# Negations of h's prefixes on GpSimd, and six rows of h's sum on ScalarE, in the steps with tile peaks

## The chip, the cores and the metric

The kernel is one program on all 8 NeuronCores of one Trainium2 chip. Every core runs the same instructions on its own 16 of the 128 sequences (and, for three scales that need all data, on all 128), and no core waits for another. The time is device microseconds of the slowest core. Before the change the median of three runs was 499.91 us (499.62 to 500.5).

## The reference, cut to what matters

A recurrence over 32 time steps, then a quantised feed-forward on its states:

```
xw = einsum('ntd,dh->nth', x, Wx) + b
h[t] = tanh(xw[t] + h[t-1] @ Wh)                    # 128 sequences, 128 features, 32 steps
ffn(h):  hq = act_qdq(h)                            # scale = max|.| / 32767 over the whole tensor
         up, gate = act_qdq(hq @ W_up'), act_qdq(hq @ W_gate')
         sig = fixed_qdq_u16(sigmoid(gate))
         o = act_qdq(act_qdq(gate * sig) * up)
         return o @ W_down'
out = x + ffn(h)
```

The recurrence with these large weights is chaotic, so the kernel computes the first 11 steps with every product and every rounding step of a chain of fused multiply-adds reproduced, and the rest in plain arithmetic.

## The kernel before, in words

**Exact steps.** `EXACT` = 11 steps (t = 0 to 10), `OWN` = 16 sequences ("rows") per core. A step multiplies the state h by Wh, and beside it the input x of the next step by Wx (c = H or X). Each product is built in the same way. TensorE makes, from diagonal matrices of the input's pieces (`h_diag`, `x_diag`), sums rounded to a grid (`grid_products`); ScalarE copies them out (`copy_grid`, L517); VectorE scans them into prefixes (`prefix_sums`, L747, two halves of eight rows); TensorE adds the low products; ScalarE copies these (`copy_low`, L524). In `h_links` and `x_links` each of the 16 rows then holds 383 values: low part, prefix and the negated prefix of each link in turn. The sum over a row is the row's matrix product.

**Who negates and who sums.** For x, GpSimd negates the prefixes (`negate`, L347 to L352) and ScalarE sums, one row per instruction with `accum_out` (`fold_x`, L540 to L550). For h, ScalarE negates (L533 to L538), and VectorE sums with two reduces of eight rows (`fold_h`, L752 to L757).

**The order in each engine's program is written out by hand; each runs it in order, and semaphores tie them together.** In step t:

- VectorE (L951 to L971): scan of half of x's links, `h_diag` in two halves (L954, L955, when TensorE has made `h_quarters`, L481), scan of the other half of x, two scans of h, side work (`early_side`, `late_side`), `fold_h` twice, `add_bias` when all x rows are summed, then `tanh(t)`, a chain of some forty short instructions that ends in the new state and its split (`h_split`, L741).
- ScalarE (L627 to L654): copies of h's grid sums with some x rows between, four copies of h's low sums with a negation of h after each pair (L634 to L637), two copies of the next x (L639), x rows 4 to 7 (L641), x rows 8 to 15 (L644), then side work in slots between copies for the next x.
- TensorE (L475 to L508): quarters of h (L479 to L483), h's grid and low products, then the next x's products with side work in the slots between. A side product has two banks, and waits until ScalarE has copied the one before the last (L439).
- GpSimd (L361 to L372): negation of x's first half, a wait for both prefixes of h, negation of x's second half, in step 3 the all-reduce of a peak, `x_diagonal(t + 2)`, in step 8 the all-reduce of the peaks of up and gate (`share`, L354 to L357, which waits for `peak_ready`).

**Side work.** Steps 0 to 2 carry the plain recurrence of all 128 sequences; step 3 the weights; steps 4 to 7 have 12 tiles each (L431 to L441, copied by ScalarE at L583), whose peaks VectorE takes one step later, in steps 5 to 8, with two reduces of 3072 values (`tile_peak`, L907 to L914). `step_tiles(t)` is 12 for t = 4 to 7 and 0 otherwise. In step 8 VectorE also makes the scales of up and gate (`scale_products`, L916 to L922) after `fold_h`, when GpSimd's all-reduce has ended; the gate tiles of steps 8 to 10 on ScalarE (L591) need them. After step 10 comes `feed_forward`, which the change doesn't touch.

Of the kernel before, what the change touches and what calls it, by code (L numbers as in the profile page):

```python
# [20 lines left out]
ACT = mybir.ActivationFunctionType  # L21
# [6 lines left out]
OWN = P // CORES  # L28
G = 4
# [5 lines left out]
CHAIN = 3 * P  # L35
# [20 lines left out]
def exact_and_plain(nc, inp, shared):  # L56
# [5 lines left out]
    with ExitStack() as ctx:  # L62
# [6 lines left out]
        def sem(name):  # L69
            return ctx.enter_context(nc.semaphore(name))  # L70

        X, H = 0, 1
# [21 lines left out]
        def step_tiles(t):  # L94

            if not 0 <= t - FIRST_TILE_STEP < TILE_STEPS:
                return 0
            return min(TILES_PER_STEP, TILES - TILES_PER_STEP * (t - FIRST_TILE_STEP))
# [68 lines left out]
        links = [shared["x_links"][:, :].rearrange("p (n a) -> p n a", a=CHAIN), sb("h_links", [P, OWN, CHAIN])]  # L167
# [49 lines left out]
        x_made_odd = sem("x_made_odd")  # L217
        negated = [sem("x_negated"), sem("h_negated")]
        x_rows_summed, xw_ready = sem("x_rows_summed"), sem("xw_ready")
        tail_op = sem("tail_op")  # L220
        z_ready, plain_ready = sem("z_ready"), sem("plain_ready")
        side_op = sem("side_op")
# [57 lines left out]

        X_BANKS = 2
        HALVES = ((0, 1), (2, 3))

        ROWS_BESIDE_GRID = (0, 0, 1, 2, 4)
        X_ORDER = ((1, HALVES[0]), (0, HALVES[1]), (1, HALVES[1]))
        PARTS = 2
        def row_parts(n):
            return [slice(i * OWN // n, (i + 1) * OWN // n) for i in range(n)]
# [28 lines left out]
        @block.gpsimd  # L317
        def _(pool):
            nc.gpsimd.memset(ident[:, :], 0.0).then_inc(ident_zero, 1)
            pool.wait_ge(ident_zero, 1)  # L320
            nc.gpsimd.affine_select(out=ident[:, :], in_=ident[:, :], compare_op=ALU.not_equal, fill=1.0,
                                    base=0, pattern=[[-1, P]], channel_multiplier=1).then_inc(ident_ready, 1)


            for st in (st_hh, st_ll, st_hl):
                nc.gpsimd.memset(f(st[X][:, :, :]), 0.0).then_inc(zeroed, 1)
            nc.gpsimd.memset(f(ones[:, :]), 1.0).then_inc(biases_ready, 1)
            for bias, value in ((bias_in, GRID_BIAS), (bias_out, -GRID_BIAS)):
                nc.gpsimd.memset(f(bias[:, :]), 0.0).then_inc(bias_zeroed, 1)
            pool.wait_ge(bias_zeroed, 2)  # L330
            for bias, value in ((bias_in, GRID_BIAS), (bias_out, -GRID_BIAS)):
                nc.gpsimd.memset(f(bias[0:1, :]), value).then_inc(biases_ready, 1)
            for st in (st_hh, st_ll, st_hl):
                nc.gpsimd.memset(f(st[H][:, :, :]), 0.0).then_inc(zeroed, 1)
            nc.gpsimd.memset(f(select[:, :, :, :]), 0.0).then_inc(zeroed, 1)
            nc.gpsimd.memset(keep[:, :, :], 1.0).then_inc(keep_set, 1)
            nc.gpsimd.memset(factor[:, :, :, :], 1.0).then_inc(zeroed, 1)
            pool.wait_ge(keep_set, 1)
            nc.gpsimd.memset(keep[:, :, 0:1], 0.0).then_inc(zeroed, 1)

            def x_diagonal(u):

                if u > 1:
                    pool.wait_ge(low_sums[X], G * (u - 1))
                spread(nc.gpsimd, X, u, f(x_piece[:, :, u, :]), slice(0, OWN)).then_inc(x_diag_ready, 1)

            def negate(c, u, i):  # L347

                pool.wait_ge(prefix_ready[c], PARTS * u + i + 1)
                rows = row_parts(PARTS)[i]  # L350
                nc.gpsimd.tensor_scalar(minus_slots(c)[:, rows, 0:P - 1], prefix_slots(c)[:, rows, 0:P - 1], -1.0, 1.0,  # L351
                                        ALU.mult, ALU.mult).then_inc(negated[c], 1)  # L352

            def share(i, w, n):  # L354
                pool.wait_ge(peak_ready, n)
                nc.gpsimd.partition_all_reduce(peak_all[:, i:i + w], peak[:, i:i + w], P,
                                               bass.bass_isa.ReduceOp.absmax).then_inc(peak_shared, 1)  # L357


            pool.wait_ge(x_ready, 4)  # L360
            for t in range(EXACT):  # L361
                negate(X, t, 0)
                pool.wait_ge(prefix_ready[H], PARTS * (t + 1))
                negate(X, t, 1)
                if t == TOKENS_STEP:
                    share(HS, 1, 1)
                if t == 0:
                    x_diagonal(1)
                if t + 2 < EXACT:
                    x_diagonal(t + 2)  # L370
                if t == PEAK_STEP:
                    share(UP, 2, 2)  # L372
# [138 lines left out]
        def _(act):  # L511
# [21 lines left out]
            def negate(c, u, i):  # L533

                act.wait_ge(prefix_ready[c], PARTS * u + i + 1)
                rows = row_parts(PARTS)[i]
                nc.scalar.mul(minus_slots(c)[:, rows, 0:P - 1], prefix_slots(c)[:, rows, 0:P - 1], -1.0) \  # L537
                    .then_inc(negated[c], 1)  # L538

            def fold_x(u, first, end):  # L540

                if u and first == 0 and end:
                    act.wait_ge(xw_ready, u)
                parts = PARTS * u + -(-end * PARTS // OWN)
                if first < end:
                    act.wait_ge(x_made_odd, parts)
                    act.wait_ge(negated[X], parts)
                for n in range(first, end):
                    row = links[X][:, n, 0:CHAIN - 1]
                    nc.scalar.activation(row, row, ACT.Copy, accum_out=sums[X][:, n:n + 1]).then_inc(x_rows_summed, 1)  # L550

            def x_grid(u, g):
                copy_grid(X, x_prod[:, g % X_BANKS, :], g, u)

# [72 lines left out]
            for t in range(EXACT):  # L627
                more_x = t + 1 < EXACT
                side_work(t, 0)
                for g in range(G):  # L630
                    copy_grid(H, h_prod[:, g, :], g, t)
                    fold_x(t, ROWS_BESIDE_GRID[g], ROWS_BESIDE_GRID[g + 1])
                side_work(t, GRID_SLOT)
                for i, half in enumerate(HALVES):  # L634
                    for g in half:
                        copy_low(H, h_prod[:, g, :], g, t)
                    negate(H, t, i)  # L637
                if more_x:
                    for g in HALVES[0]:  # L639
                        x_grid(t + 1, g)  # L640
                fold_x(t, ROWS_BESIDE_GRID[-1], OWN // 2)  # L641
                slot = GRID_SLOT + 1
                side_work(t, slot)
                fold_x(t, OWN // 2, OWN)  # L644
                for part, half in X_ORDER:
                    for g in half:
                        slot += 1
                        side_work(t, slot)
                        if more_x:
                            (x_low if part else x_grid)(t + 1, g)  # L650
                    if more_x and part:
                        make_x_odd(t + 1, HALVES.index(half))
                for slot in range(slot + 1, SLOTS_PER_STEP):
                    side_work(t, slot)  # L654
# [4 lines left out]
        def _(dve):  # L659
# [16 lines left out]
            def after(n):  # L676
                dve.wait_ge(tail_op, n)
# [74 lines left out]
            def fold_h(u, i):  # L752

                rows = row_parts(PARTS)[i]
                dve.wait_ge(low_copied[H], G * u + PAIR * (i + 1))
                dve.wait_ge(negated[H], PARTS * u + i + 1)
                return v.tensor_reduce(sums[H][:, rows], links[H][:, rows, 0:CHAIN - 1], AX.X, ALU.add)  # L757
# [193 lines left out]
            for t in range(EXACT):  # L951
                prefix_sums(X, t, 0)
                dve.wait_ge(quarters_ready, t + 1)
                spread(v, H, t, h_quarters[:, :, first_rows], first_rows).then_inc(h_diag_ready, 1)  # L954
                spread(v, H, t, h_quarters[:, :, late_rows], late_rows).then_inc(h_late_diag_ready, 1)  # L955
                prefix_sums(X, t, 1)
                for i in range(PARTS):
                    prefix_sums(H, t, i)
                early_side(t)
                late_side(t)  # L960

                for i in range(PARTS):
                    folded = op(fold_h(t, i))
                if t == TOKENS_STEP:
                    scale_states()
                if t == PEAK_STEP:
                    scale_products()
                add_bias(t)
                dve.wait_ge(xw_ready, t + 1)
                after(folded)  # L970
                tanh(t)  # L971


# [327 lines left out]
```

## Time and profile before

| | |
|---|---|
| median of 3 runs | 499.91 us (499.62 to 500.5) |
| profiled execution | 498.76 us; slowest core 6, span 497.0 us; cores 491.8 to 497.0 |
| busy, share of the span | VectorE 432.9 us (87%), ScalarE 383.5 (77%), TensorE 324.4 (65%), GpSimd 83.2 (17%) |
| negation of h on ScalarE, L537 | 22, mean 1615 ns |
| negation of x on GpSimd, L351 | 22, mean 1607 ns |
| reduce of eight rows of h on VectorE, L757 | 22, mean 3334 ns |
| one x row on ScalarE, L550 | 176, mean 537 ns, and its accumulator read, mean 215 ns |
| `x_diagonal` on GpSimd, L261 | 10, mean 3915 ns |

All rows are of core 6, the slowest. In the trace's names PE is TensorE, DVE VectorE, ACT ScalarE and POOL GpSimd. A row of a view in order of time has: start in us from the span's start, duration in us (of all instructions merged in the row), engine, line, operation, out<-in with shapes, number of instructions, and in brackets the idle time of the engine before it and what ended it. Instructions of one engine overlap a little at their ends, so the distance between two starts (the pitch) is shorter than the duration. "issue" as releaser is time in which the engine waited for nothing that the profile shows. Idle time of an engine matters only where another waits for what it does next.

### The profile page before, as it was taken

The numbers are of one execution on the slowest core, as the hardware profiler recorded it, in microseconds if no ns is written. First come the engines' busy times: TensorE is split into PE (matmuls) and PEld (weight loads), VectorE is DVE, ScalarE is ACT, GpSimd is POOL, SyncE is SP. The second block draws the span as 40 slices with busy tenths as digits, with TensorE's granted clock in tenths as the row PEclk, the third lists the DMA queues.
The fourth block names the chain that finished last, engine by engine and source line by source line (L and its number), as shares of the span: only waits on it lengthen the run. The fifth ranks groups of instructions, "written<-read, shape, count | busy, mean of one in ns | idle before, by whom it ended". The sixth has DMA issues, their size and how long they took to land. (4 is left out here: it accounts for less than half of the span.)

```text
span 497.0 us, 4568 instructions; the slowest of 8 cores (491.8 to 497.0 us)
## 1 busy us (share of the span) xinstructions
PE 324.4 (65%) x1417; PEld 234.6 (47%) x1417; DVE 432.9 (87%) x652; ACT 383.5 (77%) x771; POOL 83.2 (17%) x57
## 2 busy tenths in 40 slices
PE   0284686684775494983974975866876914689933
PEld 0273575574664372561552552554553701356413
DVE  0999479889998999999899899899997786697996
ACT  1096849869769869898898998898698997674860
POOL 0417014014011314022031130140110110000000
PEclk9996579688777565996996995985887976576966
DMA  8200000000000000000000000000000000000000
GB/s 230 95 1 1 1 0 1 0 1 1 1 1 0 0 1 1 1 0 0 2 1 0 1 1 1 1 0 0 1 1 1 1 0 0 22 0 0 1 0 22
DMA packets 2041, 4.86 MB, mean 10 GB/s; under 512 B 480, under 2 KB 1120, under 8 KB 1888
## 3 DMA queue, kind: packets, MB, share of 16 engines
q1 hardware_dynamic: 2016, 4.56, 3.2%
q8 instruction: 11, 0.18, 0.1%
q14 instruction: 14, 0.11, 0.1%
HBM read 4.30 MB, written 0.26 MB: 9 GB/s over the span
## 5 line engine op out<-in xcount | busy, mean ns | idle before, releaser
L550 ACT ACTIVATE x_links<-x_links 128x383 f32<-128x383 f32 x176 | 90.0, 537 | 0.0
L351 POOL TENSOR_SCALAR x_links<-x_links 128x1016 f32<-128x1016 f32 x22 | 35.3, 1607 | 289.4 <-DVE x_links L747 196.7
L757 DVE TENSOR_REDUCE h_sums<-h_links 128x8 f32<-128x3064 f32 x22 | 72.5, 3334 | 1.5 <-ACT h_links L537 1.4
L440 PE MATMUL side<-hs_all,wT 128*128 128x512 f32 x96 | 54.6, 691 | 28.2 <-ACT gate L583 21.5
L394 PE MATMUL x_prod<-x_diag,st_hh 128*128 128x256 f32 x88 | 40.8, 463 | 20.1 <-ACT x_grid_part L517 20.1
L747 DVE TENSOR_TENSOR_SCAN x_links<-keep,x_grid_part 128x1024 f32<-128x1024 f32 x22 | 50.3, 2285 | 0.0
L380 PE MATMUL x_prod<-ones,bias_in 128*128 128x512 f32 x44 | 26.4, 601 | 36.2 <-DVE st_hl L706 21.4
L747 DVE TENSOR_TENSOR_SCAN h_links<-keep,h_grid_part 128x1024 f32<-128x1024 f32 x22 | 48.9, 2267 | 0.0
L517 ACT ACTIVATE x_grid_part<-x_prod 128x512 f32<-128x512 f32 x44 | 25.4, 609 | 28.4 <-PE x_prod L387 28.4
L524 ACT COPY x_links<-x_prod 128x512 f32<-128x512 f32 x44 | 37.5, 863 | 8.9 <-PE x_prod L394 8.2
L530 ACT ACTIVATE x_links<-x_links 128x512 int8<-128x512 uint8 x22 | 42.7, 1941 | 0.7
L261 POOL TENSOR_TENSOR x_diag<-mask,x_piece 128x2048 fp32r<-128x2048 f32 x10 | 39.1, 3915 | 6.8 <-issue 6.8
L583 ACT ACTIVATE gate<-side,scale 128x512 f32<-128x512 f32 x48 | 33.0, 706 | 9.3 <-PE side L440 8.9
L448 PE MATMUL side<-hs_all,wT 128*128 128x512 f32 x48 | 28.5, 720 | 17.1 <-ACT gate L591 17.1
L440 PEld LDWEIGHTS side<-hs_all,wT 128*128 128x128 f32 x96 | 19.1, 218 | 43.2 <-ACT gate L583 27.6
L550 ACT ACTIVATION_READ_ACCUMULATOR x_links<-x_links 128x1 f32 x176 | 37.9, 215 | 0.0
L517 ACT ACTIVATE h_grid_part<-h_prod 128x512 f32<-128x512 f32 x44 | 25.6, 597 | 15.7 <-PE h_prod L387 15.6
L261 DVE TENSOR_TENSOR h_diag<-mask,h_prod 128x1024 fp32r<-128x1024 f32 x22 | 25.8, 1214 | 12.6 <-PE h_prod L481 12.6
L394 PEld LDWEIGHTS x_prod<-x_diag,st_hh 128*128 128x128 f32 x88 | 21.3, 242 | 30.7 <-ACT x_grid_part L517 24.8
L415 PE MATMUL side<-hs_all,wx 128*128 128x128 f32 x64 | 17.6, 365 | 27.9 <-ACT hs_all L561 27.8
L537 ACT ACTIVATE h_links<-h_links 128x1016 f32<-128x1016 f32 x22 | 35.5, 1615 | 0.0
L524 ACT COPY h_links<-h_prod 128x512 f32<-128x512 f32 x44 | 34.3, 871 | 0.0
(189 smaller groups left out, 951.8 us busy)
## 6 DMA issues: line engine op xcount, KB each, us to landing
hs_all<-in_xT_all SPq DMA_DIRECT2D x1, 2048.0 KB, 11.1
gate<-in_w_ffn SPq DMA_DIRECT2D x1, 576.0 KB, 12.2
gate<-in_x_rep SPq DMA_DIRECT2D x1, 352.0 KB, 3.7
gate<-in_wx_rep SPq DMA_DIRECT2D x1, 256.0 KB, 3.5
gate<-in_wh_rep SPq DMA_DIRECT2D x1, 256.0 KB, 5.4
xT_own<-in_xT_own SPq DMA_DIRECT2D x1, 256.0 KB, 12.3
x_own<-in_x_own SPq DMA_DIRECT2D x1, 256.0 KB, 3.3
out<-x_own SPq DMA_DIRECT2D x2, 128.0 KB, 1.9
```

The source lines that it names most:

```text
L261: return engine.tensor_tensor(diagonal(c, u)[:, :, rows, :], mask[:, :].unsqueeze(1).unsqueeze(1).broadcast_to(shape), quarters.unsqueeze( ...
L351: nc.gpsimd.tensor_scalar(minus_slots(c)[:, rows, 0:P - 1], prefix_slots(c)[:, rows, 0:P - 1], -1.0, 1.0, ALU.mult, ALU.mult).then_inc(neg ...
L394: last = nc.tensor.matmul(out[:, s], st[c][:, g, :], diagonals(c, u, g, b), start=False, stop=(st is st_ll), skip_group_check=True)
L440: nc.tensor.matmul(side[n % SIDE_BANKS][:, :], wT[:, j, m, :], token_chunk(c), start=True, stop=True).then_inc(y_ready, 1)
L517: nc.scalar.mul(bank_slots(grid_part[c], g), groups(bank), -1.0).then_inc(grid_copied[c], 1)
L524: nc.scalar.copy(bank_slots(low_slots(c), g), groups(bank)).then_inc(low_copied[c], 1)
L530: nc.scalar.activation(x_last_bytes(I8)[:, rows, late_links], x_last_bytes(U8)[:, rows, late_links], ACT.Copy, scale=-128.0).then_inc(x_ma ...
L537: nc.scalar.mul(minus_slots(c)[:, rows, 0:P - 1], prefix_slots(c)[:, rows, 0:P - 1], -1.0) \
L550: nc.scalar.activation(row, row, ACT.Copy, accum_out=sums[X][:, n:n + 1]).then_inc(x_rows_summed, 1)
L583: nc.scalar.activation(y_stage[:, i, :], side[n % SIDE_BANKS][:, :], ACT.Abs, scale=scale[:, HS:HS + 1]) \
L747: v.tensor_tensor_scan(links[c][:, rows, :].rearrange("p n (k a) -> p (n k) a", a=3)[:, :, 1], keep[:, :, :].rearrange("p n k -> p (n k)") ...
L757: return v.tensor_reduce(sums[H][:, rows], links[H][:, rows, 0:CHAIN - 1], AX.X, ALU.add)
```

## The change

In steps whose predecessor has tiles (t = 5, 6, 7, 8), GpSimd makes both negations of h's prefixes, after its wait for h's prefixes and ahead of the negation of x's second half; ScalarE doesn't make them. In the same steps VectorE's second reduce covers rows 8 and 9 only, and ScalarE sums rows 10 to 15 of h, one instruction a row, between x rows 4 to 7 and x rows 8 to 15. The tanh waits for these sums.

```diff
+        h_rows_summed = sem("h_rows_summed")
...
+        def h_rows_on_scalar(t):
+            return 6 if step_tiles(t - 1) else 0
...
             for t in range(EXACT):
                 negate(X, t, 0)
                 pool.wait_ge(prefix_ready[H], PARTS * (t + 1))
+                if step_tiles(t - 1):
+                    for i in range(PARTS):
+                        negate(H, t, i)
                 negate(X, t, 1)
...
+            def fold_h(u):
+
+                rows = h_rows_on_scalar(u)
+                if rows:
+                    act.wait_ge(low_copied[H], G * (u + 1))
+                    act.wait_ge(negated[H], PARTS * (u + 1))
+                for n in range(OWN - rows, OWN):
+                    row = links[H][:, n, 0:CHAIN - 1]
+                    nc.scalar.activation(row, row, ACT.Copy, accum_out=sums[H][:, n:n + 1]).then_inc(h_rows_summed, 1)
...
                     for g in half:
                         copy_low(H, h_prod[:, g, :], g, t)
-                    negate(H, t, i)
+                    if not step_tiles(t - 1):
+                        negate(H, t, i)
...
                 fold_x(t, ROWS_BESIDE_GRID[-1], OWN // 2)
+                fold_h(t)
...
                 rows = row_parts(PARTS)[i]
+                if i:
+                    rows = slice(rows.start, OWN - h_rows_on_scalar(u))
                 dve.wait_ge(low_copied[H], G * u + PAIR * (i + 1))
...
                 after(folded)
+                if h_rows_on_scalar(t):
+                    dve.wait_ge(h_rows_summed, sum(h_rows_on_scalar(u) for u in range(t + 1)))
                 tanh(t)
```

## Rows read from the trace of the kernel before

**Rows 1.** Stretches: length, busy PE, PEld, DVE, ACT, POOL (instructions), granted clock, DMA, GB/s.

```profile
245.20:281.20 36.00, 26.29 (x112) 17.06 (x111) 34.17 (x52) 32.25 (x64) 6.76 (x3) 0.86 0.00 1
...
232.40:234.40 2.00, 1.98 (x3) 0.94 (x4) 2.00 (x1) 1.29 (x2) 0.00 (x0) 0.50 0.00 0
```

**Rows 2.** VectorE in order of time, ends of steps 5, 7 and 8.

```profile
245.14 0.18 DVE L741 TENSOR_TENSOR h_split<-hs_own,h_split 128x16 fp32r<-128x16 f32 x1
...
248.90 2.35 DVE L261 TENSOR_TENSOR h_diag<-mask,h_prod 128x1024 fp32r<-128x1024 f32 x2 [1.38 <-PE h_prod L481]
...
320.87 2.35 DVE L261 TENSOR_TENSOR h_diag<-mask,h_prod 128x1024 fp32r<-128x1024 f32 x2 [1.16 <-PE h_prod L481]
...
356.04 2.33 DVE L261 TENSOR_TENSOR h_diag<-mask,h_prod 128x1024 fp32r<-128x1024 f32 x2
```

**Rows 3.** TensorE in order of time, steps 5 and 8.

```profile
232.42 3.78 PE L440 MATMUL side<-hs_all,wT 128*128 128x512 f32 x4 [6.10 <-ACT gate L583]
...
247.05 1.02 PE L440 MATMUL side<-hs_all,wT 128*128 128x512 f32 x2
247.51 1.35 PE L481 MATMUL h_prod<-h_split,select 128*128 128x16 f32 x8
...
353.97 1.06 PE L481 MATMUL h_prod<-h_split,select 128*128 128x16 f32 x8 [0.74 <-DVE h_split L741]
```

**Rows 4.** ScalarE in order of time, step 5.

```profile
220.35 1.62 ACT L537 ACTIVATE h_links<-h_links 128x1016 f32<-128x1016 f32 x1
221.86 1.54 ACT L524 COPY h_links<-h_prod 128x512 f32<-128x512 f32 x2
223.22 1.61 ACT L537 ACTIVATE h_links<-h_links 128x1016 f32<-128x1016 f32 x1
224.67 1.10 ACT L517 ACTIVATE x_grid_part<-x_prod 128x512 f32<-128x512 f32 x2
...
227.65 0.54 ACT L550 ACTIVATE x_links<-x_links 128x383 f32<-128x383 f32 x1
...
231.68 1.27 ACT L583 ACTIVATE gate<-side,scale 128x512 f32<-128x512 f32 x2
```

**Rows 5.** GpSimd in order of time, step 5.

```profile
221.95 1.60 POOL L351 TENSOR_SCALAR x_links<-x_links 128x1016 f32<-128x1016 f32 x1 [7.97 <-DVE h_links L747]
223.47 3.66 POOL L261 TENSOR_TENSOR x_diag<-mask,x_piece 128x2048 fp32r<-128x2048 f32 x1
```

**Rows 6.** VectorE in order of time, middle of step 5.

```profile
217.42 4.45 DVE L747 TENSOR_TENSOR_SCAN h_links<-keep,h_grid_part 128x1024 f32<-128x1024 f32 x2
221.78 6.58 DVE L914 TENSOR_REDUCE y_amax<-gate 128x1 f32<-128x3072 f32 x2
228.29 6.58 DVE L757 TENSOR_REDUCE h_sums<-h_links 128x8 f32<-128x3064 f32 x2
```

**Rows 7.** One line, L351: instructions, ns min/median/max, first and last start.

```profile
L351 POOL TENSOR_SCALAR x_links<-x_links x22: 1559/1598/1932, 31.5 to 399.9; 128x1016 f32<-128x1016 f32 x22
```

**Rows 8.** GpSimd in order of time, steps 3 and 8.

```profile
157.20 0.41 POOL L356 PARTITION_ALL_REDUCE peak_all<-peak  x1 [5.79 <-issue]
...
331.38 3.67 POOL L261 TENSOR_TENSOR x_diag<-mask,x_piece 128x2048 fp32r<-128x2048 f32 x1
341.35 0.37 POOL L356 PARTITION_ALL_REDUCE peak_all<-peak  x1 [6.30 <-issue]
```

**Rows 9.** VectorE in order of time, step 8.

```profile
336.32 0.16 DVE L948 TENSOR_REDUCE peak<-y_amax 128x2 f32<-128x8 f32 x1
...
342.92 0.16 DVE L920 TENSOR_SCALAR scale<-peak_all 128x2 f32<-128x2 f32 x1
```

**Rows 10.** All engines in order of time, step 3.

```profile
164.44 4.14 POOL L261 TENSOR_TENSOR x_diag<-mask,x_piece 128x2048 fp32r<-128x2048 f32 x1 [6.83 <-issue]
...
165.06 3.94 DVE L805 TENSOR_TENSOR terms<-v_split,sq_split 128x352 f32<-128x352 f32 x1
```

**Rows 11.** One line, L805: as Rows 7.

```profile
L805 DVE TENSOR_TENSOR terms<-v_split,sq_split x22: 539/572/3943, 60.0 to 413.5; 128x352 f32<-128x352 f32 x22
```

## The prediction

> **What bounds the kernel now.** I read the traces in the order of the exact steps, since the diff acts in four of them: t = 5, 6, 7 and 8, the steps that follow a step with tiles. The view of stretches says that both VectorE and ScalarE are nearly full there: step 6 lasts 36.0 us, with VectorE busy for 34.2 and ScalarE for 32.3 [rows 1]. Busy shares can't tell which of the two sets the step's length, so I went to the hand-over between steps. VectorE finishes the new state (h_split, 245.14 + 0.18 = 245.32 us), scans half of x's links in the meantime, and then sits idle for 1.38 us until TensorE has the quarters, at 248.90; the two steps behind it wait for the same thing, the last for 1.16 us [rows 2]. TensorE shows why: its eight matmuls for the quarters begin at 247.51, right behind a side tile at 247.05 and 2.2 us after h_split was there [rows 3]. TensorE works in order, its side tiles wait for banks that ScalarE empties, and in step 5 it had waited 6.10 us for ScalarE before it could go on at 232.42 [rows 3]. So at the ends of steps 5, 6 and 7 the late path is ScalarE's instruction stream, and VectorE has room: 1.2 us or more of visible idle, 2.2 us counted at h_split.
>
> The end of step 8 is the other way round. TensorE waits 0.74 us for h_split there [rows 3], and h_diag at 356.04 has no idle before it [rows 2]. VectorE's stream sets that end.
>
> **ScalarE's part in steps 5 to 7.** Two negations go. They take the stretches 220.35 to 221.86 and 223.22 to 224.67, so 1.51 + 1.45 = 2.96 us [rows 4]. Six rows of h are added, in the same form as the x rows: eight of those take from 227.65 to 231.68, 0.504 us each with the accumulator read inside [rows 4], so 6 x 0.504 = 3.02 us. Without any overlap a row would cost 0.537 + 0.215 = 0.75 us by the page's two groups of this line (in the table above), which would add 1.5 us; none would be free, since each is a pass over 383 elements. I take 0.504, as that is the pitch of the very same loop. By itself the exchange costs +0.06 us, that is nothing. ScalarE is not relieved.
>
> **The wait that is added.** The h rows wait for negated[H], which now comes from GpSimd. ScalarE would reach them at 227.65 - 2.96 = 224.69 us. GpSimd starts its work behind h's second prefix at 221.95, and a negation has a pitch of 1.52 us (221.95 to 223.47) and a duration of 1.60 [rows 5]; VectorE's scans of h ended at 217.42 + 4.45 = 221.87 [rows 6], so a hand-over is 0.08 us. The second negation of h is done at 221.95 + 1.52 + 1.60 = 225.07, and ScalarE goes on at 225.15, 0.46 us late. A negation of h on GpSimd isn't in the trace; that of x has the same shape, so I take its row, whose 22 instructions lie between 1.56 and 1.93 us [rows 7], with 1.93 as the far end (+0.7 us for two) and the end of no wait at all below (-0.46). Queued behind the waiting instruction are the last eight x rows, the tiles and the copies of x's banks on ScalarE, behind those TensorE's side tiles and quarters, and behind these VectorE's h_diag: all of the late path. x's second half is negated later too, at about 226.7 us, but its rows start only at 228.17. So ScalarE's remaining stream moves by 0.46 + 0.06 = 0.52 us a step, and three steps give 3 x 0.52 = +1.6 us.
>
> **VectorE's part.** The second reduce of h shrinks from eight rows to two. The pair of reduces takes 6.58 us, one 3.33 [rows 6]; in proportion to the rows the second is 0.83, so 2.4 us go. Its ends are no gain and all of 3.3 us. In steps 5 to 7 this is off the late path: h_split comes 2.4 us sooner, and VectorE waits 2.4 + 0.5 us longer for the quarters. The wait for h_rows_summed costs nothing: those rows are done at 228.2, the reduces at 228.29 + 3.25 + 0.83 = 232.4. x's rows end 0.5 us after 231.68, about there too. No DMA and no instruction of SyncE is touched.
>
> **Step 8.** Here the 2.4 us would be worth something, up to the 0.74 us by which TensorE is early, less 0.5 for ScalarE's new wait. But VectorE must also have the peaks of the tiles from GpSimd (scale_products, L920), and they come later. GpSimd's queue is: the negations, x_diagonal(10), then the all-reduce. x_diagonal ended at 331.38 + 3.67 = 335.05, the peak was ready at 336.32 + 0.16 = 336.48, and the all-reduce began only at 341.35, after 6.30 us in which the profile shows no instruction and no releaser; the earlier one, in step 3, had 5.79 us before it [rows 8, 9]. So changing over to this operation costs GpSimd some 6 us, and the gap counts from the end of the operation ahead. The two negations of h push x_diagonal, and with it the gap, back by 2 x 1.52 = 3.04 us. The all-reduce then starts at 344.39 and ends at 344.76, and L920 runs at about 344.8, where it ran at 342.92 [rows 9], right behind the reduces; VectorE itself would be there at 340.5. This is +1.9 us on the stream that sets the end of step 8. If the gap is that of step 3, it is 338.09 + 5.79 + 0.37 + 0.08 = 344.33, +1.4; if it is the time from the peak on (336.48 to 341.35, 4.87 us), 343.4, +0.5; if it vanished, VectorE would be free at 340.5 and the end would come 0.74 - 0.5 = 0.2 us sooner. I take +1.9, from the same step's row. ScalarE's gate tiles wait for the same instruction and so move by at most as much.
>
> The Trainium skill, page GPSIMD Engine Reference, section 2.1 Instruction dispatch, has about 6 us (5.95) for the first call to newly loaded code of GpSimd, with no instruction visible. By its figure the term would be an estimated +1.6; the trace's two gaps, 5.79 and 6.30, stand on both sides of it [rows 8].
>
> **A collision that I price but don't expect.** In step 3 x_diagonal runs on GpSimd from 164.44 for 4.14 us, and a two-operand VectorE instruction that started at 165.06 took 3.94 us and ended within 0.5 us of it [rows 10]; the median of this line is 0.57 [rows 11]. So an x_diagonal that reached into the tanh chain would cost about 3.4 us a step. With the change it ends in step 5 at 223.47 + 3.66 + 3.04 = 230.2, and the chain's first such instruction comes at 232.4 or later: 2.2 us to spare. The Trainium skill, page SBUF — State Buffer, section SBUF: two separate sides, says that GpSimd and VectorE operations with two SBUF inputs lock each other out for a whole instruction; by that rule a reduce, with one input, isn't held, and the trace agrees, as the pair of reduces beside x_diagonal (221.78) takes the same 6.58 us as the next pair without it [rows 6].
>
> **The sum.** 1.6 + 1.9 = +3.5 us. After step 8 all engines start anew from h_diag, so nothing gives it back. The profiled execution took 498.76 us (span 497.0 and 1.8 around it) and would take 502.2; the median shown is 1.15 us higher, 499.91, so I forecast 503.4. TensorE's clock adds scatter: it stands at 1.2 GHz (0.50) when the tiles go on at 232.42 after the wait of 6.10 us, and ScalarE is busy for only 1.29 of these 2.00 us, as it waits for them [rows 1, 3]. So a rise that comes sooner or later moves a step by a few tenths. TensorE's wait now begins some 3 us sooner, since x's first two banks are copied sooner, which doesn't help it.
>
> **Rivals.**
> - *VectorE sets the pace.* Its busy time is the larger (34.2 of 36.0) [rows 1]. Then each step loses 2.4 us, 9.7 in all: 490.2 us. It decides if TensorE reaches the quarters before h_split in spite of its side work, as it does in step 8. Against it stand the three waits of VectorE for TensorE [rows 2]. A part of it (ScalarE's stream shorter than I think, by more than the 0.5) would end near 498.
> - *It evens out.* ScalarE's wait hides in waits for TensorE that it has anyway, and GpSimd's gap counts from the peak: 0 to 0.5 + 0.4 us, so about 500.5. For it: ScalarE idles 3.7 us in a step of 36 [rows 1]. Against it: those gaps are TensorE's answer to ScalarE's own copies, so they move along.
> - *It is worse.* GpSimd's negations take 1.9 us, or the low clock lasts longer, or x_diagonal meets the tanh chain: +0.7 to +3.4 a step; with 0.7 to 1 in each it is 506. For it: one negation of 1.93 us is there [rows 7].
> - *It does nothing of the kind* (negations or rows not moved) has no room: the code moves them by the step number alone.
>
> **Chances.** Forecast, +1.5 to +5.3 us (501.4 to 505.2): 0.68. VectorE's pace, whole or in part: 0.12. Even: 0.12. Worse: 0.08, of which 0.03 for the collision. What can be told from no change is 0.2%, 1.0 us. Faster 0.12, same 0.12, slower 0.76. The range runs from 500.0, to take in most of the even case, to 506.0, half of the worse one: 0.68 + 0.10 + 0.04.
>
> **What the new profile would show.** Right: VectorE idle before h_diag in steps 6, 7 and 8 at about 4 us (1.38 + 2.4 + 0.5); steps 5 to 7 longer by some 0.5 us each; a ScalarE wait of about 0.5 us ahead of the first h row; an idle VectorE of about 4 us ahead of L920 until GpSimd's all-reduce, which starts some 3 us later in its step. Wrong: h_diag following h_split without idle in steps 6 to 8 and each step shorter; or L920 right behind the reduces; or a step whose length changes where its ScalarE wait doesn't.

## The result

The changed kernel takes 503.31 us (median of 4 runs, 502.79 to 503.62), against 500.0 us for the kernel before in the same set (499.62 to 500.5): a ratio of 1.0064, with a 95% interval of 1.0047 to 1.0082. It is 3.3 us slower. The forecast was 503.4. Each ratio in this document is taken over all runs outside the chip's slower second state, and so differs a little from the quotient of two medians.

The profile after, its sums of busy time by engine:

```profile
span 501.0 us, 4620 instructions; the slowest of 8 cores (497.7 to 501.0 us)
## 1 busy us (share of the span) xinstructions
PE 321.0 (64%) x1417; PEld 233.0 (47%) x1417; DVE 423.1 (84%) x652; ACT 384.3 (77%) x811; POOL 94.9 (19%) x65
```

VectorE is relieved by 9.8 us (432.9 to 423.1), which is four times the 2.4 us of the reduces; GpSimd has 11.7 us more; ScalarE stays where it was (383.5 to 384.3). None of the 9.8 us arrives in the time. Where they go stands in VectorE's rows at the hand-overs of steps 5, 6 and 7, and in step 8 (the profile after, core 7, VectorE in order of time; columns as in [rows 2]):

```profile
249.93 2.35 DVE L262 TENSOR_TENSOR h_diag<-mask,h_prod 128x1024 fp32r<-128x1024 f32 x2 [4.14 <-PE h_prod L488]
...
286.75 2.35 DVE L262 TENSOR_TENSOR h_diag<-mask,h_prod 128x1024 fp32r<-128x1024 f32 x2 [4.71 <-PE h_prod L488]
...
323.55 2.35 DVE L262 TENSOR_TENSOR h_diag<-mask,h_prod 128x1024 fp32r<-128x1024 f32 x2 [4.68 <-PE h_prod L488]
...
339.00 0.16 DVE L969 TENSOR_REDUCE peak<-y_amax 128x2 f32<-128x8 f32 x1
...
347.08 0.17 DVE L941 TENSOR_SCALAR scale<-peak_all 128x2 f32<-128x2 f32 x1 [3.80 <-POOL peak_all L360]
```

The idle time ahead of `h_diag` was 1.2 to 1.7 us [rows 2] and is 4.1 to 4.7: the saved 2.4 us and more are waited away for TensorE's quarters. In step 8 VectorE sits 3.80 us ahead of `scale_products`, where it had no idle [rows 9].

ScalarE in step 5 of the same profile. It is through with x row 7 at about 225.43 (224.93 plus the pitch of 0.504) and starts the first h row at 225.90, 0.47 us later; the view calls 0.31 of it idle. In all cores and in all four steps this wait is 0.43 to 0.50 us. The six h rows and eight x rows then run at the old pitch, up to the tile at 232.98:

```profile
224.93 0.57 ACT L557 ACTIVATE x_links<-x_links 128x383 f32<-128x383 f32 x1
...
225.90 0.52 ACT L567 ACTIVATE h_links<-h_links 128x383 f32<-128x383 f32 x1 [0.31 <-POOL h_links L355]
...
228.44 0.51 ACT L567 ACTIVATE h_links<-h_links 128x383 f32<-128x383 f32 x1
...
232.98 1.24 ACT L600 ACTIVATE gate<-side,scale 128x512 f32<-128x512 f32 x2
```

And GpSimd in steps 5 and 8, whose rows before were [rows 5, 8]: two negations of h ahead of that of x, and in step 8 the all-reduce 5.90 us after the end of x_diagonal:

```profile
222.68 3.13 POOL L355 TENSOR_SCALAR h_links<-h_links 128x1016 f32<-128x1016 f32 x2 [8.01 <-DVE h_links L766]
225.74 1.59 POOL L355 TENSOR_SCALAR x_links<-x_links 128x1016 f32<-128x1016 f32 x1
...
337.11 3.67 POOL L262 TENSOR_TENSOR x_diag<-mask,x_piece 128x2048 fp32r<-128x2048 f32 x1
346.68 0.37 POOL L360 PARTITION_ALL_REDUCE peak_all<-peak  x1 [5.90 <-issue]
```

**Steps by length.** For each core I took the distance from one `h_diag` start to the next in its trace; the table has the median of the eight cores, in us, for all kernels of this study. Where two kernels have the same program in a step from 5 to 8, their medians agree within 0.1 us (changed kernel and e1, e5 and e7, e8 and e9); the runs' times resolve about 1 us. Step 9 resolves less: only e7 and e9 change it, and over the others it lies between 33.9 and 35.4.

| kernel | step 5 | 6 | 7 | 8 | 9 | time, us | ratio (95%) |
|---|---|---|---|---|---|---|---|
| before | 35.86 | 36.28 | 35.64 | 35.17 | 34.83 | 500.0 | |
| after | 36.22 | 36.82 | 36.82 | 36.60 | 34.93 | 503.31 | 1.0064 (1.0047 to 1.0082) |
| e1 x_diagonal(10) early | 36.29 | 36.80 | 36.80 | 34.22 | 33.86 | 499.58 | 0.9995 (0.9978 to 1.0011) |
| e2 negations alone | 34.95 | 34.57 | 35.05 | 36.59 | 35.21 | 498.32 | 0.9974 (0.9957 to 0.9992) |
| e3 rows alone | 39.10 | 38.40 | 39.26 | 35.44 | 34.52 | 508.86 | 1.0181 (1.0155 to 1.0206) |
| e4 x first | 35.97 | 36.36 | 35.67 | 36.62 | 35.42 | 501.82 | 1.0040 (1.0017 to 1.0063) |
| e5 two rows | 34.35 | 34.33 | 34.36 | 36.66 | 34.92 | 496.20 | 0.9917 (0.9889 to 0.9944) |
| e6 no rows | 34.45 | 34.43 | 34.44 | 38.10 | 35.35 | 498.35 | 0.9965 (0.9945 to 0.9985) |
| e7 all steps | 34.38 | 34.36 | 34.34 | 36.63 | 33.46 | 494.21 | 0.9875 (0.9845 to 0.9904) |
| e8 step 8 as before | 34.34 | 34.30 | 34.27 | 34.39 | 34.14 | 494.45 | 0.9878 (0.9842 to 0.9915) |
| e9 more steps | 34.34 | 34.31 | 34.28 | 34.39 | 32.92 | 488.62 | 0.9773 (0.9739 to 0.9808) |

e1 to e4 ran beside runs of the kernel before of 499.78 us, e5 to e7 of 500.14, e8 and e9 of 499.86. From before to after, steps 5, 6 and 7 are 0.36, 0.54 and 1.18 us longer, step 8 is 1.43 longer and step 9 0.10, which is within its scatter: 3.6 us together.

### The profile page after: what moved, and what is told of

It is laid out like the page before. It is cut to its first block and busy times, and to the rows that moved or that the text cites. A ratio compares the mean times of both kernels' runs of the same rounds, so it can differ in the third digit from the quotient of the medians.

```text
span 501.0 us, 4620 instructions; the slowest of 8 cores (497.7 to 501.0 us)
## 1 busy us (share of the span) xinstructions
PE 321.0 (64%) x1417; PEld 233.0 (47%) x1417; DVE 423.1 (84%) x652; ACT 384.3 (77%) x811; POOL 94.9 (19%) x65
## 3 DMA queue, kind: packets, MB, share of 16 engines
q1 hardware_dynamic: 2016, 4.56, 3.2%
## 5 line engine op out<-in xcount | busy, mean ns | idle before, releaser
L778 DVE TENSOR_REDUCE h_sums<-h_links 128x8 f32<-128x3064 f32 (+1 forms) x22 | 62.9, 2899 | 1.5 <-ACT h_links L544 1.4
L447 PEld LDWEIGHTS side<-hs_all,wT 128*128 128x128 f32 x96 | 19.3, 220 | 53.4 <-ACT gate L600 37.9
L1081 PE MATMUL y<-hs_all,wT 128*128 128x512 f32 x48 | 32.6, 784 | 0.0
L387 PEld LDWEIGHTS x_prod<-ones,bias_in 128*128 128x128 f32 x44 | 9.8, 222 | 45.0 <-DVE st_hl L725 21.5
## 6 DMA issues: line engine op xcount, KB each, us to landing
hs_all<-in_xT_all SPq DMA_DIRECT2D x1, 2048.0 KB, 11.7
```

The lines of the kernel that those rows point to most:

```text
L387: nc.tensor.matmul(out, bias_in[:, :], ones[:, :], start=True, stop=False)
L447: nc.tensor.matmul(side[n % SIDE_BANKS][:, :], wT[:, j, m, :], token_chunk(c), start=True, stop=True).then_inc(y_ready, 1)
L1081: nc.tensor.matmul(y[n % Y][:, :], wT[:, 0, m, :], tokens[:, s], start=True, stop=True) \
```

## The experiments

**e1: the all-reduce's place in GpSimd's queue.** All edits of this study are made in the changed kernel.

```diff
                 negate(X, t, 0)
+                if t == PEAK_STEP:
+                    x_diagonal(t + 2)
...
-                if t + 2 < EXACT:
+                if t + 2 < EXACT and t != PEAK_STEP:
                     x_diagonal(t + 2)
```

> The changed kernel, with one thing moved: in step 8 GpSimd makes x_diagonal(10) right after negating x's first half, and not ahead of the all-reduce of the peaks. Theory (the 1.4 us that step 8 became longer are GpSimd's: two more negations in its queue ahead of the all-reduce): the all-reduce starts some 3.6 us sooner, VectorE finds its result there after the reduces, and step 8 (h_diag to h_diag) falls from a median of 36.6 us to about 35.2 or a little less; the kernel comes to 501.6, +1.6 against before. Rival (step 8 is longer because ScalarE sums six rows of h and waits for GpSimd there too): step 8 stays at 36.6 and the kernel at 503.3.

Measured: 499.58 us, and step 8 at 34.22. GpSimd in step 8 of e1 (core 2):

```profile
321.67 3.65 POOL L262 TENSOR_TENSOR x_diag<-mask,x_piece 128x2048 fp32r<-128x2048 f32 x1 [1.35 <-PE x_prod L406]
...
342.76 0.37 POOL L363 PARTITION_ALL_REDUCE peak_all<-peak  x1 [5.80 <-issue]
```

VectorE in the same step of e1:

```profile
325.54 2.28 DVE L771 TENSOR_TENSOR_SCAN x_links<-keep,x_grid_part 128x1024 f32<-128x1024 f32 x1
...
338.81 4.20 DVE L783 TENSOR_REDUCE h_sums<-h_links 128x8 f32<-128x3064 f32 x2
...
343.16 0.17 DVE L946 TENSOR_SCALAR scale<-peak_all 128x2 f32<-128x2 f32 x1
```

The all-reduce is there almost as VectorE gets through its reduces. The rows of h and ScalarE's wait for GpSimd are still in this kernel, so the rival falls: step 8's cost is GpSimd's queue. The step even ends 0.95 us earlier than in the kernel before, which I had not expected (35.2). The reason is a slack that I had read too small. The 0.74 us by which TensorE was early [rows 3] is counted at h_split, but between h_split and `h_diag` VectorE still had a scan of 2.28 us to do, which covers TensorE's quarters. In the kernel before, TensorE could have served the next `h_diag` about 2 us sooner: its last side tiles of step 8 begin 30.48 us after the step's `h_diag`, the quarters can begin 1.31 us behind them (as in e3) and `h_diag` 1.39 us after these (as in e1), which makes 33.2 us against 35.17 (an estimate; core 6). In e1 itself those tiles begin 31.56 us after the step's `h_diag` (core 2), since ScalarE comes later there and TensorE's clock rose 6.1 us after TensorE went on, for 5.2 in the kernel before; so the step took 34.2 and not 33.2. Step 9 became 1.0 us shorter as well. Why stays open: with the same program it lies between 34.1 and 35.4 in the other kernels.

**e2 and e3: each half alone.** e2:

```diff
         def h_rows_on_scalar(t):
-            return 6 if step_tiles(t - 1) else 0
+            return 0
```

e3, at both places where the negations are made:

```diff
-                if step_tiles(t - 1):
-                    for i in range(PARTS):
-                        negate(H, t, i)
...
-                    if not step_tiles(t - 1):
-                        negate(H, t, i)
+                    negate(H, t, i)
```

> Half of the change: GpSimd negates h's prefixes in steps 5 to 8, as in the changed kernel, but VectorE still sums all 16 rows of h. Theory (steps 5 to 7 are set by ScalarE's stream): it loses 2.96 us of negations a step, but then waits some 2.1 us for the second negation of x, which GpSimd now makes third; steps 5 to 7 become about 0.9 us shorter than before each, step 8 1.4 longer: 500.0 - 2.7 + 1.4 = 498.7. Rival (VectorE sets the pace): VectorE's work is that of before, so steps 5 to 7 keep their lengths and the kernel comes to 501.4.

> The other half: ScalarE sums six rows of h in steps 5 to 8, and still makes both negations of h itself. Theory: ScalarE's stream is 6 x 0.504 = 3.0 us longer in each of steps 5 to 7, and in step 8 3.0 less the 0.74 us by which it was early: 500.0 + 9.1 + 2.3 = 511.4; VectorE's idle ahead of h_diag grows to 1.4 + 2.4 + 3.0 = 6.8 us. Rival (VectorE sets the pace): 2.4 us a step are gained, 490.3.

Measured: e2 498.32 us, steps 5 to 7 shorter by 0.9, 1.7 and 0.6, step 8 longer by 1.42; e3 508.86 us, steps 5 to 7 longer by 3.2, 2.1 and 3.6, 9.0 in all against 9.1 expected. VectorE's work is that of before in e2 and is 2.4 us a step less in e3, and yet the steps shrink in e2 and grow in e3: both rivals fall, and steps 5 to 7 follow ScalarE's stream. Step 8 of e2 is that of the changed kernel (36.59 for 36.60) although VectorE sums all rows in it, so there the six rows bought nothing. The 6.8 us of idle time that I expected in VectorE in e3 are there, but in two places: 3.7 to 4.7 us ahead of `h_diag`, and 2.4 ahead of `add_bias`, where VectorE waits for the x rows, which ScalarE sums later. The limit on e2's gain in step 5 is in ScalarE's row of step 5, the wait for the second negation of x behind the two of h:

```profile
227.01 0.52 ACT L560 ACTIVATE x_links<-x_links 128x383 f32<-128x383 f32 x1 [1.85 <-POOL x_links L358]
```

VectorE's own pace is near as well: its idle time ahead of the next `h_diag` is 0.8 us or less in every core of e2, and in step 6 it is nothing in five of the eight.

In step 8 of e3 I expected +2.3 us and got +0.27. The slack of 2 us that I had taken for 0.74 explains this in part: TensorE goes on 3.0 us later there, which would leave +1.0. The rest goes with TensorE's clock. In six cores of e3 it rose 3.5 us after TensorE went on, and the step took 35.4 to 35.5 us; in the other two it rose after 5.1 and 5.7 us, as late as in most cores of the kernel before (4.8 to 5.2 in seven of them), and the step took 36.3 and 36.5.

**e4: the wait taken away by order.**

```diff
+                negate(X, t, 1)
                 if step_tiles(t - 1):
                     for i in range(PARTS):
                         negate(H, t, i)
-                negate(X, t, 1)
...
-                fold_h(t)
                 slot = GRID_SLOT + 1
                 side_work(t, slot)
                 fold_x(t, OWN // 2, OWN)
+                fold_h(t)
```

> The changed kernel with the wait taken away by order: GpSimd negates x's second half ahead of h's halves, and ScalarE sums x rows 8 to 15 ahead of the six rows of h. Theory (ScalarE's wait of 0.46 us for GpSimd is what makes steps 5 to 7 longer, its exchange of work being even): the wait is gone, steps 5 to 7 fall by 0.46 us each against the changed kernel and step 8 stays: 503.3 - 1.4 = 501.9. Rival (TensorE's clock, low for longer after its longer wait of 9.5 instead of 6.1 us, makes them longer): steps 5 to 7 stay near 36.2, 36.8 and 36.8 us, and the kernel at 503.3.

Measured: 501.82 us. Steps 5 to 7 are 35.97, 36.36 and 35.67, within 0.11 us of those of the kernel before, and step 8 stays at 36.62. ScalarE now goes from the last x row to the first h row at the plain pitch, and TensorE still waits far longer than the 6.10 us of before [rows 3] (e4, core 0, step 5). ScalarE:

```profile
228.07 0.54 ACT L560 ACTIVATE x_links<-x_links 128x383 f32<-128x383 f32 x1
...
228.58 0.54 ACT L570 ACTIVATE h_links<-h_links 128x383 f32<-128x383 f32 x1
```

TensorE:

```profile
232.36 3.78 PE L450 MATMUL side<-hs_all,wT 128*128 128x512 f32 x4 [9.06 <-ACT gate L603]
```

So the longer wait of TensorE isn't what made the steps longer; ScalarE's wait is. But taking it away gave 1.9 us over the three steps, not 3 x 0.46 = 1.4. The surplus is in step 7. TensorE's clock in the kernel before and in the changed one (stretches of step 7 on core 7, columns as in [rows 1]); first the kernel before:

```profile
304.60:306.50 1.90, 1.89 (x3) 0.85 (x4) 1.90 (x1) 1.27 (x2) 0.00 (x0) 0.50 0.00 0
...
308.30:309.90 1.60, 1.60 (x10) 1.12 (x9) 1.57 (x7) 1.52 (x2) 0.00 (x0) 1.00 0.00 0
```

Then the changed kernel:

```profile
306.80:308.30 1.50, 1.50 (x2) 0.82 (x3) 1.43 (x10) 1.23 (x2) 0.00 (x0) 0.50 0.00 0
308.30:310.00 1.70, 1.70 (x4) 0.68 (x2) 1.70 (x7) 0.69 (x1) 0.00 (x0) 0.50 0.00 0
310.00:311.60 1.60, 1.60 (x7) 1.24 (x6) 1.57 (x5) 0.69 (x1) 0.00 (x0) 0.50 0.00 0
311.60:313.00 1.40, 1.40 (x5) 0.65 (x4) 1.37 (x3) 1.09 (x2) 0.00 (x0) 0.68 0.00 0
```

Before, TensorE went on at 304.6 at 1.2 GHz (0.50) and was at 2.4 GHz from 308.3 on, 3.7 us later; after, it went on at 306.8 and was still at 1.2 GHz at 311.6, 4.8 us later. ScalarE's stretch from the first tile copy to `make_x_odd`, its instruction behind the next copies of x's low sums, lasts 6.17 us there before and 6.71 after.

The other cores say the same. ScalarE's first tile copy lies 18.7 us behind the step's `h_diag` in the kernel before, 19.3 in the changed kernel and 18.8 in e4, within 0.1 us in all cores and in all three steps. So the change adds the same 0.6 us everywhere, and what differs between steps is when the clock rises after TensorE goes on. In step 7 of the kernel before that is after 2.9 to 3.6 us in seven cores, and their steps last 35.4 to 35.7 us. In core 3 it is 5.5 us, with nothing changed in the program, and its step lasts 36.3:

```profile
299.70:305.20 5.50, 5.48 (x11) 3.13 (x12) 5.36 (x17) 3.04 (x5) 0.00 (x0) 0.50 0.00 0
```

In the changed kernel it is 4.7 to 5.7 us in all eight cores (36.7 to 36.8 us), in e4 2.9 to 3.4 us in seven (35.4 to 35.7 us) and 5.0 in one (36.4 us). So the surplus of step 7 goes with the clock's later rise, from core to core as from kernel to kernel. Why the clock rose later isn't shown, as no run moved it alone.

**e5 and e6: how much work each engine should have.** Both have e1's and e4's edits; e5 has two rows of h on ScalarE in place of six, e6 none:

```diff
-            return 6 if step_tiles(t - 1) else 0
+            return 2 if step_tiles(t - 1) else 0
```

> The changed kernel with both orders mended (x's second half negated first and its rows summed first; x_diagonal(10) early in step 8) and with two rows of h on ScalarE in place of six. Theory: a step is the longer of two streams. VectorE's floor is 34.57 us less 0.417 a row (34.57 is 35.95 - 1.38, 36.25 - 1.68 and 35.72 - 1.16 in the kernel before), ScalarE's is its 36.0 less 2.96 plus 0.504 a row. At two rows these are 33.7 and 34.05, so steps 5 to 7 fall to about 34.05 us each, 5.9 below before, and step 8, set by VectorE, to 34.3: 493.2 in all. Rival (what counted in the changed kernel was only the wait and the queue, ScalarE's amount of work not): steps 5 to 7 return to their lengths before, 499.5 in all.

> As the run with two rows, but with no row of h on ScalarE, so that it only loses its 2.96 us. Theory: VectorE's floor of 34.57 us sets steps 5 to 7 (ScalarE's stream is 33.0), 4.3 below before, VectorE has no idle time ahead of h_diag, and step 8 stays at 35.2: 495.5. Rival (ScalarE's stream still sets the pace, shorter by all of its 2.96 us): steps of 33.0, 491.

Measured: e5 496.20 us, e6 498.35. Steps 5 to 7 are as the two streams say: 34.35 us in e5 (34.05 expected), and 34.44 in e6 (34.57 expected), where VectorE has no idle time ahead of `h_diag` in any core. Both rivals fall. Step 8 was a miss in both, 36.66 and 38.10 for expected 34.3 and 35.2. The cause is in two rows of step 8 of e5 (core 5), one of GpSimd:

```profile
318.44 3.65 POOL L262 TENSOR_TENSOR x_diag<-mask,x_piece 128x2048 fp32r<-128x2048 f32 x1
```

and one of VectorE:

```profile
319.69 4.56 DVE L771 TENSOR_TENSOR_SCAN x_links<-keep,x_grid_part 128x1024 f32<-128x1024 f32 x1
```

The scan takes 4.56 us where it takes 2.28 otherwise. x_diagonal ends at 318.44 + 3.65 = 322.09, and the scan ends 2.16 us later, at 324.25: it was held until then. GpSimd's queue isn't the cause here, since in no core of e5 or e6 did VectorE wait for the all-reduce (e5, core 5):

```profile
335.22 5.80 DVE L783 TENSOR_REDUCE h_sums<-h_links 128x8 f32<-128x3064 f32 x2
340.94 0.16 DVE L946 TENSOR_SCALAR scale<-peak_all 128x2 f32<-128x2 f32 x1
```

This is the collision that the prediction priced for the tanh chain, at another place, and I hadn't looked for it when I wrote e1. In e1 it just doesn't happen, since `h_diag` waits so long for TensorE that x_diagonal is through at 325.32, 0.2 us ahead of the scan at 325.54.

**e7: all steps.** e5, and GpSimd negates h in the other steps too (ScalarE in none):

```diff
-                negate(X, t, 1)
-                if step_tiles(t - 1):
-                    for i in range(PARTS):
-                        negate(H, t, i)
+                if step_tiles(t - 1):
+                    negate(X, t, 1)
+                for i in range(PARTS):
+                    negate(H, t, i)
+                if not step_tiles(t - 1):
+                    negate(X, t, 1)
```

> As the run with two rows, and GpSimd negates h's prefixes in the other seven steps too, there ahead of the negation of x's second half, as VectorE's reduces follow the scans at once. Theory: in steps 0, 1, 2, 3, 4, 9 and 10 VectorE waits for x rows or h's negation on ScalarE (15.4 and 1.4 us over five steps), so most of them become 1 to 2 us shorter: about 8 us below the run with two rows, 485. Rival (GpSimd's later x_diagonal collides with the tanh chain, at up to 3.4 us a step, or VectorE waits for GpSimd's first negation, 1.7 us a step): no gain against the run with two rows, or a loss of up to 10 us.

Measured: 494.21 us, 2.0 us below e5, where 8 were expected. Steps 1, 2, 4 and 9 are 1.9, 2.2, 1.2 and 1.4 us shorter than in the kernel before, but step 0 is 2.7 longer and step 3 1.1 longer. So theory and rival both hold in part: most steps gain, and GpSimd's longer queue takes much of it back. In step 0 x_diagonal(1), which step 0 itself needs, starts 3.0 us later. In step 3 VectorE waits 2.6 to 3.1 us for the all-reduce; in the kernel before it had no such wait, and 1.7 us (0.6 in two cores) ahead of `add_bias` instead. Then a scan of the tanh chain that takes 1.26 us elsewhere is caught by x_diagonal. That is no new loss, as the kernel before loses as much to another instruction of the chain in that step [rows 10] (e7, core 2):

```profile
162.74 0.15 DVE L925 TENSOR_SCALAR scale<-peak_all 128x1 f32<-128x1 f32 x1 [2.77 <-POOL peak_all L363]
...
169.64 4.69 DVE L845 TENSOR_TENSOR_SCAN fma<-factor,addend 128x528 f32<-128x528 f32 x1
```

**e8 and e9: the versions that follow.** e8 is e5 with x_diagonal(10) in its old place and h's negations of step 8 on ScalarE; e9 adds the negations on GpSimd in steps 1, 2, 4, 9 and 10 (in e7's order).

```diff
+        def h_negated_on_pool(t):                 # e8 has the bracket alone
+            return t in (1, 2, 4, 9, 10) or (step_tiles(t - 1) and t != PEAK_STEP)
```

> As the run with two rows, but in step 8 ScalarE makes h's negations as in the kernel before, and x_diagonal(10) is back in its old place. Theory (step 8 of the run with two rows was long because GpSimd's x_diagonal held VectorE's scan of x for 2.3 us): the scan takes 2.28 us again, and GpSimd's queue ahead of the all-reduce is that of before, so step 8 is VectorE's 35.2 less the 0.83 us of two rows: 34.4, against 36.66; steps 5 to 7 stay at 34.35. 2.3 us below the run with two rows, 0.987 of before, 493.7. Rival (step 8 is long because of GpSimd's later all-reduce or ScalarE's rows of h): step 8 stays above 36.

> As the run before it in this set, with h's negations on GpSimd also in steps 1, 2, 4, 9 and 10 (not 0 and 3, which became 2.9 and 1.0 us longer when all steps were changed), there ahead of the negation of x's second half. Theory (ScalarE's stream of x rows sets those steps too, and GpSimd has the time): steps 1, 2, 4 and 9 fall by the 1.7, 2.1, 1.5 and 1.4 us that they fell in the run with all steps, 10 by about 1, 7.7 in all: 0.972 of before, 486. Rival (those gains were only steps 0 and 3 handing their loss on): no more than 2 us below the run before it.

Measured: e8 494.45 us (493.7 expected), step 8 at 34.39 as expected; the scan of x is back at 2.28 us and `scale_products` follows the reduces. e8 takes back the collision and the longer queue at once; that it was the collision that held e5 is read from e5's rows above (e8, core 5):

```profile
319.33 2.28 DVE L769 TENSOR_TENSOR_SCAN x_links<-keep,x_grid_part 128x1024 f32<-128x1024 f32 x1
...
338.31 0.16 DVE L944 TENSOR_SCALAR scale<-peak_all 128x2 f32<-128x2 f32 x1
```

e9 takes 488.62 us, 2.3% less than before (interval 1.9 to 2.6%), where 486 was expected: steps 1 and 2 fell by 1.9 and 2.2 us and step 9 by 1.9, step 4 did not (35.72 for 35.66). Its cores lie between 34.8 and 37.5 us in step 4, and between 35.1 and 37.1 in the kernel before. Why e7 gained in that step and e9 did not stays open.

## Why the prediction was right, point by point

- *What bounds the steps.* Right. Steps 5 to 7 are ScalarE's stream (e2, e3, and e6, where it ceases to be), the end of step 8 is VectorE's. VectorE's idle ahead of `h_diag`, forecast at about 4 us, is 4.1 to 4.7. The 2.2 us "counted at h_split" for steps 5 to 7 and the 0.74 us for step 8 were the wrong measures of slack: in the first VectorE's scan hides part of it (the visible 1.2 to 1.7 us are about what e6 gave back), in the second it adds to it (about 2 us).
- *The even exchange on ScalarE.* Right: its busy time changed by 0.8 us in four steps, the h rows run at a pitch of 0.51, and e4 without the wait has the steps of before within 0.11 us.
- *The added wait.* The wait itself is 0.47 us, for 0.46 worked out, and ScalarE's first tile copy comes 0.6 us later in each step, for 0.52. The term was mis-sized all the same: 2.1 us over three steps for 1.6, since in step 7 the later start also met a longer stretch at 1.2 GHz. The text had this as scatter, of a few tenths to either side; in the medians it fell on one side.
- *VectorE's part.* Right: the pair of reduces is 4.20 us for 6.58, and it is worth nothing in this kernel: in steps 5 to 7 it becomes idle time, and step 8 is as long in e2, without it.
- *Step 8.* The mechanism was right, e1 shows it; the size was not, +1.43 us for +1.9. The 6.30 us gap of core 6 was above that of the other seven cores (5.76 to 6.05). After, it is 5.90 (5.64 to 6.10 over the cores), and with the 5.79 of step 3 the text's lower figure, +1.4, was the measured one. The case "if the gap vanished" had -0.2 us; e1, where it is out of the way, has -0.95, again by the slack.
- *The sum* of 3.5 us met 3.3 because one term was 0.5 us too low and the other 0.5 too high. That they cancelled is luck; the mechanisms behind both are shown. The even case and VectorE's pace as a rival are refuted by e4 and e3.
- *The collision.* As priced, it did not occur in the changed kernel: x_diagonal ends in step 5 at 227.26 + 3.65 = 230.91, ahead of the tanh chain. It came in step 8 of e5 and e6, where I had moved x_diagonal myself.

## What to carry to other kernels

Moving work off the engine with the highest busy share brings nothing if it waits at the hand-over anyway; look which engine has idle time there, and price the move by the stream of the other. Here one half of the change (negations to GpSimd) was worth taking and the other (six rows to ScalarE) ate it; with two rows on ScalarE (worth only 0.1 us a step against none in steps 5 to 7), the order so that nothing waits and GpSimd's queue ahead of the all-reduce left alone, the same idea gives 1.2%, and 2.3% with more steps. Before an engine's queue gets another instruction, list everything behind it, and who waits for that.

## What I had not expected of the hardware

- GpSimd's gap ahead of the all-reduce of steps 3 and 8 is 5.6 to 6.4 us in all cores of all the traces here, and it runs from the end of GpSimd's operation ahead, whether the peak is ready by then (the changed kernel) or not yet (before, e6); a second gap, 6.6 to 7.9 us, lies ahead of the first x_diagonal behind the all-reduce of step 3.
- A scan of VectorE with both operands in SBUF is held by a GpSimd operation with two SBUF operands until that ends (4.56 us for 2.28 in e5, 5.25 in e6, 4.69 for 1.26 in e7), while the reduces beside the same operation keep 3.33 us, and `h_diag`, which reads one of its two operands from PSUM, keeps 1.2 us beside it in e1 and e5. The Trainium skill, page SBUF — State Buffer, section SBUF: two separate sides, states this as a lock held for a whole instruction by whichever side starts first. The traces agree: in each of these three rows GpSimd had started first.
- How long TensorE stays at 1.2 GHz after it goes on in steps 5 to 8 differed from 2.9 to 6.2 us between cores and steps of these traces. In step 7 of the kernel before, 2.9 us went with a step of 35.4 us and 5.5 us with one of 36.3, with the same program on both cores.
